# Gated linear attention: key halves of the second diagonal score block cross the column tiles

**Profile.** One profiled execution on the slowest core, in us unless ns is written; L12 is line 12 of the kernel. 1 busy time (PEld: TensorE's weight loads), 2 busy tenths in 40 slices (PEclk: granted clock), 3 DMA queues, 4 the chain that ended last, 5 costly groups with the idle time before them and its releaser, 6 DMA issues. The chain is left out here.

```text
span 2117.8 us, 39395 instructions
## 1 busy us (share of the span) xinstructions
PE 1913.5 (90%) x15688; PEld 1360.7 (64%) x15701; DVE 1489.6 (70%) x2079; ACT 1218.7 (58%) x2386; POOL 843.2 (40%) x494
## 2 busy tenths in 40 slices
PE   6999999998599776889999999998699999959998
PEld 5777776444599554756766666665466666635665
DVE  4566656676799794567877778784499999954455
ACT  4333333766455375556666666674499999953222
POOL 3222223655000363014444444444688888830000
PEclk9999999999799997979999999998699999989999
DMA  2000000000000002000000000000000000015442
GB/s 76 19 19 19 19 19 4 1 1 1 2 1 1 1 1 70 2 14 2 1 2 2 2 1 2 2 2 1 1 2 2 2 2 2 2 36 121 96 92 56
DMA packets 31332, 36.91 MB, mean 17 GB/s; under 512 B 6096, under 2 KB 19568, under 8 KB 31152
## 3 DMA queue, kind: packets, MB, share of 16 engines
q1 hardware_dynamic: 31152, 34.39, 6.6%
HBM read 31.83 MB, written 2.56 MB: 16 GB/s over the span
## 5 line engine op out<-in xcount | busy, mean ns | idle before, releaser
L2174 POOL TENSOR_TENSOR b_lg<-b_lg,b_decay 128x2048 f32<-128x2048 f32 x64 | 290.8, 4544 | 52.5 <-DVE b_lg L2138 52.4
L1860 POOL TENSOR_TENSOR gl_AT<-gl_AT 128x768 f32<-128x768 f32 x64 | 130.1, 2033 | 302.1 <-DVE gl_AT L1805 302.1
L2101 ACT ACTIVATE b_lg<-b_lg,b_nm 128x256 f32<-128x256 f32 x512 | 217.6, 501 | 6.9 <-DVE b_nm L2143 6.9
L2138 DVE TENSOR_SCALAR b_lg<-ps 128x2048 f32<-128x2048 f32 x64 | 146.6, 2291 | 40.6 <-PE ps L2003 39.5
L2020 PE MATMUL ps<-eye,b_lg 128*128 128x128 f32 x1024 | 141.5, 282 | 14.4 <-ACT b_lg L2101 13.7
L2143 DVE TENSOR_REDUCE b_nm<-b_lg 128x8 f32<-128x2048 f32 x64 | 145.6, 2275 | 1.7 <-POOL b_lg L2174 1.5
L2020 PEld LDWEIGHTS ps<-eye,b_lg 128*128 128x128 f32 x1024 | 114.4, 144 | 47.3 <-ACT b_lg L2101 23.5
L163 PE MATMUL ps<-m_diag,m_g 128*128 128x128 f32 x1024 | 128.9, 287 | 17.6 <-DVE m_g L244 15.0
L244 DVE TENSOR_TENSOR_SCAN m_g<-m_du,m_a 128x1028 f32<-128x1028 f32 x64 | 140.9, 2273 | 1.4 <-PE ps L163 0.9
L163 PEld LDWEIGHTS ps<-m_diag,m_g 128*128 128x128 f32 x1024 | 123.9, 201 | 25.2 <-DVE m_g L244 12.7
L2343 ACT ACTIVATE x_a<-ps,x_b 128x512 f32<-128x512 f32 x72 | 49.5, 687 | 139.6 <-PE ps L2295 94.3
(11 more groups left out here) (381 smaller groups left out, 4823.9 us busy)
## 6 DMA issues: line engine op xcount, KB each, us to landing
x_gb<-gate_rows SPq DMA_DIRECT2D x14, 1024.0 KB, 9.9
l_w<-in_wl SPq DMA_DIRECT2D x12, 322.0 KB, 2.8
x_res<-in_x SPq DMA_DIRECT2D x8, 256.0 KB, 5.2
x_gb<-gate_rows SPq DMA_DIRECT2D x16, 128.0 KB, 3.0
out<-x_res SPq DMA_DIRECT2D x8, 256.0 KB, 2.3
x_w<-in_x_w SPq DMA_DIRECT2D x3, 576.0 KB, 5.3
l_spread<-kw_rows SPq DMA_DIRECT2D x12, 128.0 KB, 2.4
gl_bias<-in_g_bg SPq DMA_DIRECT2D x1, 512.0 KB, 4.9
```

The lines of the kernel that those rows point to most:

```text
L1860: nc.gpsimd.tensor_tensor(A[:, 0], A[:, 0], A[:, 1], ALU.add).then_inc(s_sum, 1)
L2101: ins = nc.scalar.activation(lg[:, s % LG, k // 2, k % 2], lg[:, s % LG, k // 2, k % 2], ACT.Exp, bias=nm[:, s % LG, k:k + 1])
L2138: nc.vector.tensor_scalar(lg[:, s % LG].rearrange("p g t k -> p (g t k)"), ps[:, 0:4].rearrange("p g k -> p (g k)"), -CLAMP, CLAMP, ALU.ma ...
L2174: nc.gpsimd.tensor_tensor(lg[:, s % LG].rearrange("p g t k -> p g (t k)"), lg[:, s % LG].rearrange("p g t k -> p g (t k)"), decay[:].rearr ...
```

**Starting point.**

| | us |
|---|---|
| median of 3 runs | 2120.07 (2119.04 to 2124.32) |
| the profiled execution | 2119.58 |
| its span in the trace | 2117.8 |
| PE busy in the span | 1913.5 (90%) |
| VectorE (DVE) busy | 1489.6 (70%) |
| ScalarE (ACT) busy | 1218.7 (58%) |
| GpSimd (POOL) busy | 843.2 (40%) |

**Computes.**

```
g = jnp.cumsum(gc, axis=1)
qg = qc * jnp.exp(g)
kg = kc * jnp.exp(-g)
A = jnp.einsum('cthd,cshd->chts', qg, kg)
A = A * jnp.tril(jnp.ones((C, C), q.dtype))
o_intra = jnp.einsum('chts,cshe->cthe', A, vc)
```

**Change tried.** In the second diagonal block (columns 256 to 383 of the scores) the first key half now goes to column half 64 to 127, and so to partitions 64 to 127, and the second key half to column half 0 to 63. Its values and its masks follow the same order: the value projection of the second 128 tokens and the expert mask of that block are each written by two matmuls of 64 keys, one to each column half, and the constant triangle of that block is laid out with its halves exchanged.

```diff
--- before.py
+++ after.py
@@ -1473,7 +1473,14 @@
                                                       tile_position=(0, 64 * t))
                         mm.then_inc(s_lp, 1)
                     elif kind == "v":
-                        nc.tensor.matmul(bank, tok(part), gw["v"][:], start=True, stop=True).then_inc(s_vp, 1)
+                        if part == 0:
+                            mm = nc.tensor.matmul(bank, tok(0), gw["v"][:], start=True, stop=True)
+                        else:
+                            for half in range(2):
+                                at = 64 - 64 * half
+                                mm = nc.tensor.matmul(bank[at:at + 64], tok(1)[:, 64 * half:64 * half + 64], gw["v"][:], start=True, stop=True,
+                                                      tile_position=(0, at))
+                        mm.then_inc(s_vp, 1)
                     elif kind == "mT":
                         for t in range(2):
                             mm = nc.tensor.transpose(bank[0:64, P * t:P * t + P], gates[:, 2 * b + t].rearrange("p k e -> p (k e)"), eye[:])
@@ -1522,8 +1529,14 @@
                         for t in range(2):
                             for k, done in enumerate((s_smp, s_ppp)):
                                 R = slice(32 * k, 32 * k + NE)
-                                mm = nc.tensor.matmul(banks[k][:, T * t:T + P * t], mT[R, t], mT[R, t:2].rearrange("p t c -> p (t c)"),
-                                                      start=True, stop=True, tile_position=(32 * k, 0))
+                                tok = mT[R, t:2].rearrange("p t c -> p (t c)")
+                                if k == 0 or t == 0:
+                                    mm = nc.tensor.matmul(banks[k][:, T * t:T + P * t], mT[R, t], tok, start=True, stop=True, tile_position=(32 * k, 0))
+                                else:
+                                    for half in range(2):
+                                        at = 64 - 64 * half
+                                        mm = nc.tensor.matmul(banks[k][at:at + 64, T:T + P], mT[R, 1, 64 * half:64 * half + 64], tok, start=True, stop=True,
+                                                              tile_position=(32 * k, at))
                                 if t == 1:
                                     mm.then_inc(done, 1)
 
@@ -1566,10 +1579,11 @@
                     for keys, queries, col in ((640 if J % 2 else T, 512, P), (T, 0, 0), (T + P, P, T)):
                         for half in range(2):
                             skip = 64 * half if col != P else 0
+                            at = 64 * half if col != T else 64 - 64 * half
                             for hh in range(2):
                                 R = slice(DK * hh, DK * hh + DK)
-                                mm = nc.tensor.matmul(ps[64 * half:64 * half + 64, SC[hh], col + skip:col + P], a[R, keys + 64 * half:keys + 64 * half + 64],
-                                                      a[R, queries + skip:queries + P], start=True, stop=True, tile_position=(DK * hh, 64 * half))
+                                mm = nc.tensor.matmul(ps[at:at + 64, SC[hh], col + skip:col + P], a[R, keys + 64 * half:keys + 64 * half + 64],
+                                                      a[R, queries + skip:queries + P], start=True, stop=True, tile_position=(DK * hh, at))
                     mm.then_inc(s_sc, 1)
 
                 def values(n):
@@ -2425,7 +2439,7 @@
     mid = ((s_ > 63) & (s_ <= t_)).astype(np.float32) - ((s_ <= 63) & (s_ > t_))
     d["g2_Dd"] = (np.stack([np.stack([mid, s_ > t_], 1), np.stack([mid, s_ <= t_], 1)], 1) / 16.0).astype(np.float32)
     d["g2_mids"] = (np.stack([np.concatenate([s_[:, 0:1] > 63, mid], 1), np.concatenate([mid, s_[:, 0:1] <= 63], 1)], 1) / 16.0).astype(np.float32)
-    d["g2_tri"] = (np.concatenate([s_ <= t_, np.ones((P, P)), s_ <= t_], axis=1) * 64 ** -0.5).astype(np.float32)
+    d["g2_tri"] = (np.concatenate([s_ <= t_, np.ones((P, P)), (s_ + 64) % P <= t_], axis=1) * 64 ** -0.5).astype(np.float32)
     for k in ("Wq", "Wk", "Wv", "Wo", "Wqb"):
         d["g2_" + k] = f["L2_ffn_" + k]
     d["g2_Wqa_T"] = f["L2_ffn_Wqa"].T
```

**Predicted.** The prediction took TensorE's matmuls to bound the gated linear attention stage. Saving 13.7 us in score groups, less 3 us for splits (about 2) and waits (about 1), gave 11 us less, about 2109 us, range 2104 to 2119 us.

**Effect.** Change in run time: -0.29%.

The changed kernel took 2116.74 us (median of 11 runs, 2111.60 to 2118.78) against 2120.23 us for the kernel before beside it (11 runs, 2115.47 to 2124.67). The ratio is 0.9971, with an interval of 0.9958 to 0.9984. It goes by the means, 2114.98 and 2121.13 us, 6.2 us apart: the times of either kernel fall into two groups some 5 us apart, and a median can jump from one to the other.

What follows compares the result with a forecast made beforehand.

Steps and rivals of the forecast that it cites:

- TensorE sets the pace of the attention stage: Gated linear attention stage: matmuls busy 33.87 of 34.00 us, VectorE 26.92 us, so shorter matmul groups should shorten the stage.
- The score groups last as long as their fuller column half, and 64 columns less save 0.107 us in each of 128: Score groups of the attention stage: crossing cuts the fuller column half from 384 to 320 columns, saving 13.7 us in all.
- waits for VectorE's factors: Attention stage: some of the gain may be lost to TensorE waiting for VectorE's factors, about 1 us.
- The rival: Score groups: 24 weight loads spanning 0.63 us set the length, crossing saves nothing, time 2122 us; no separate chance given.
- The two splits together cost about 2 us: Value projection and mask product, sixteen each: split into column halves running side by side, adding about 2 us.
- the mask product's part: Mask product in the attention stage: its split was taken to add as much as the value projection's, 0.95 to 1.02 us.

**Why the time came out a few us lower and not 11.**

The forecast was 2109 us, 11 us under the kernel before; the changed kernel was 3.5 us lower by medians in the first series and 9.5 in the second, with ratios of 0.9971 and 0.9964, or 6 to 8 us. The sum of the forecast failed: the stage that it was about gave 1.8 us. The larger part of the measured gain came from a stage where the forecast had not looked. That the time still lay well inside its range, 2104 to 2119 us, was luck, since 1.8 us alone would have left it near the upper end, at about 2118 us.

**TensorE sets the pace of the attention stage.** Right. It is busy for 33.79 us in 34.00 us after the change as well, and in the changed kernel what the groups of matmuls gain and lose (-0.61 + 0.51 us) shows in the sequence (-0.11 us) to 0.01 us.

**The score groups last as long as their fuller column half, and 64 columns less save 0.107 us in each of 128.** The mechanism was right. The size was 0.088 us (0.803 to 0.715 us from start to next start), and in one step of eight nothing was saved: there the next group waits for ScalarE's decays, and took as long as before to start (1.00 us, now with 0.21 us idle). That makes 0.61 us a sequence, 9.8 us in sixteen instead of 13.7. The forecast had set about 1 us aside for waits for VectorE's factors; the waits cost 1.4 us (0.088 us in each of sixteen sequences), but for ScalarE. The rival, that 24 weight loads set the length of a score group, is refuted, since the loads are the same 24 and still span 0.63 us, and the group became shorter.

**The two splits together cost about 2 us.** This is the step that failed. They cost 0.51 us a sequence, 8 us in sixteen. The forecast put the mask product's part as equal to that of the value projection, 0.07 us, on the ground that two column halves run side by side. They do, but not beside what was there: the split left one 32x128 matmul and two 32x64 matmuls where two 32x128 matmuls had run together. The two small ones began only behind the others and took 0.37 us of their own, so that the mask product went from 0.85 to 1.21 us. With that split alone in the kernel before, uncrossed, it took 1.21 us too; with the whole product as eight matmuls in 32x64 tiles, in the changed kernel, 0.81 us, and the sequence 33.94 instead of 34.26 us. The page "TensorEngine Tiling (Array Packing)" of the Trainium skill, section Key Properties, says that "Changing tiling mode (not just tile) drains the TensorE"; these runs agree, with 0.37 us for a pass whose 128 columns alone are 0.21 us by the rate of the 256-column matmuls, 0.43 us each. The value projection cost 0.06 us, near the forecast of 0.07 us, and 0.09 us more ahead of it, where the transposes now run into a change of shape. With the value projection in one matmul again the sequence lost 0.15 us, from 33.94 to 33.79 us.

**Main cause of the small gain in the stage.** The crossing is worth 0.61 us a sequence, and its splits give 0.51 us back, 0.36 of them in the mask product: 34.37 to 34.26 us, 1.8 us in all.

**Main cause of the measured outcome.** The larger part lies in the experts stage, which the diff does not touch: it takes 208.0 to 208.5 us in the two traces of the changed kernel and 211.7 to 213.1 us in the two of the kernel before, 3 to 5 us more. The longer program of TensorE has moved the packets in which it is fetched. Before, one of them fell on the fourth write of the gates to memory, which landed after 3.4 us instead of 1.6, and the broadcast behind it, for which VectorE waits, came later. With as many records added to the kernel before as the change adds, as waits that are already satisfied, the experts stage took 208.2 us; with the same waits on top of the change, which makes about a whole packet, 210.7 us, and the gate write 2.9 us. The page "Runtime: NRT & Kernel Launch" of the Trainium skill, section Instruction fetch mechanics, says that an engine's instruction memory is refilled in 16 KiB blocks, and that the cost of crossing a block boundary is "mostly hidden". The block size agrees with the queue's 16.4 KB a packet; here a block cost 1.3 to 1.9 us where it met the gate write.

What stays open: the collision with the gate write accounts for 1.6 to 1.8 us of the 3 to 5 us. The steps behind it are also longer, 25.1 to 25.4 us between VectorE's waits for the broadcast against 24.7 to 25.2 us in the changed kernel, and program packets fall into those broadcasts too; that this is their cause was not tested by itself. One run speaks for a cause beside the gate write: with the last block of the mask product in halves in both masks, the program had moved by three quarters of a packet, the fourth gate write landed after 1.5 us, and the experts stage still took 211.2 us. One of the two traces of the kernel before has 1.4 us more ahead of its second gate write than the other (18.1 and 16.7 us from the stage's first matmul), which is scatter. And the stretch between the attention stage and the experts took from 436.6 to 439.2 us in the ten traces, for no cause that was tested.

**What to carry to other kernels.**

Price a split into tiles by the tile shapes that stand next to it in TensorE's order: a lone change of shape inside a group costs a pass of its own, and it can be cheaper to split everything in the group alike (0.81 us for eight matmuls of one shape against 1.21 us for five of two). When instructions are added to a long unrolled program, look also at stages that the edit does not touch: compare them trace by trace, and move the program by harmless instructions before a small gain is put down to the edit. A saving in a group counts only where the next group does not wait for another engine.

**What the runs showed of the hardware.**

- A change of tile shape between neighbouring groups of fp32 matmuls cost about 0.1 us: transposes of two 128-column records took 0.22 us ahead of whole-array matmuls and 0.31 us ahead of tiled ones.
- Satisfied waits were not free on TensorE: 256 of them (128 records), placed in 5.1 us of idle time, lengthened it to 16.4 us, and the matmul behind them started 11.6 us later.
- A program packet of 16.4 KB that came during a 32 KB write to memory made it land after 2.9 to 3.5 us instead of 1.5 to 1.6 us.
- With TensorE's program moved by 64 or 128 records, counted modulo 256, the experts stage, which no edit touched, took 207.9 to 208.5 us in five traces, and with 0 or 192 it took 210.7 to 213.1 us in five.
